# Weighted segment sums of a graph kernel: aligned groups with extra passes, multiplies moved from GpSimd to VectorE, picks shared with ScalarE

## Chip, cores and metric

One core of one Trainium2 chip. The time is device microseconds of one execution of the whole program; lower is better.

## What is computed

Two graph-attention layers over 6250 nodes with 128 features and 206250 edges. The change concerns only how each layer adds up its weighted edge values per node, in the reference the two lines marked below.

```python
h = relu(layernorm(x));  x = x + L0(h, edge_attr, ...)
    # in L0, edges sorted by their node src, 8 heads:
    agg    = segment_sum(a[:, :, None] * v_e, src)            # <- weighted sum, with
    self_c = segment_sum(v_e * self_m[:, None, None], src)    #    weight (self - a)
h = relu(layernorm(x));  x = x + L1(h, ...)
    # in L1, edges sorted by their node dst, 4 heads:
    out = segment_sum(src_feat * w[..., None], dst)           # <- weighted sum
```

## The kernel before, in words

Nodes lie in 49 windows of 128 (`WINDOWS`). Each layer sorts its edges by node into HBM rows; a window's edges begin at a tile of 128 rows. Four tiles (`TILES`) are a group of 512 rows (`GROUP`); there are 415 groups (`GROUPS`). Stages follow each other with a barrier between them: scores and values for each edge, a segment softmax that writes the weights, `weighted_sums`, and the layer's output. `weighted_sums` is called twice: call 1 reads values from `values` and weights from `scores` (8 heads), call 2 values from `by_dst` (512 of 544 bytes a row) and weights from `alphas` (4 heads).

In the stage behind call 1, ScalarE's L1449 and L1455 take their bias or scale from a column of SBUF, L1445 doesn't; VectorE's L1488 and L1511 are instructions of the kinds that choose and weigh are.

A pass of `weighted_sums` handles 512 rows of one window. Because a window need not begin at a group, each window has blocks of its own, which overlap the next window's rows; 451 passes (`SUMS`) cover the worst case. Lists made once, before the sorts, give each pass its start tile (`sum_start`), its window (`sum_window`) and its first node (`sum_first`).

In a pass SyncE loads the start tile's number from SBUF into a register (L1241), waits until the pass 12 before has been summed and issues the values' DMA (L1263, 256 KB). ScalarE's queue does the same for the weights (L1273), which hold the edge's node number as one column (`key`). GpSimd multiplies the values by the head's weight in place (L1284, 128x512). VectorE makes `pick`, four 128x128 matrices of ones and zeros that say which of the window's nodes a row belongs to (choose, L1299, 128x512). TensorE waits for both (L1317, L1318) and adds up pick times values over the four tiles in one of 3 PSUM banks (L1321; a float32 matmul is two records each of weight load and matmul, so 8 per pass). VectorE loads the window's number (L595) and adds the bank to `total` (add, L1310).

`pipelined` (L41) writes each engine's order out: at step t, VectorE does choose(t) and then add(t-2). The first and last passes are written out with constants; between them stands a loop over 12 slots (`WIDE`) whose addresses and wait values are register work. There are 12 slots of values and weights and 4 of picks: choose(t) waits until pass t-4 has been summed.

Of the kernel before, what the change touches and what calls it, by code (L numbers as in the profile page):

```python
# [77 lines left out]
def gnn_kernel(nc, x, src, dst, edge_attr, edge_type, Wq, Wk, Wv, Wek, Wev, Wexp, Wout, bout, W_rel, attn, out):  # L78
# [15 lines left out]
    FULL = TAIL // TILES  # L94
    GROUPS = -(-((P * COLS + WINDOWS * (P - 1)) // P) // TILES)
    SUMS = (P * COLS + WINDOWS * (GROUP - 1)) // GROUP
# [64 lines left out]
    sum_window = [lists[64:65, n * SUMS:(n + 1) * SUMS] for n in range(2)]  # L161
    sum_start = [lists[96:97, n * SUMS:(n + 1) * SUMS] for n in range(2)]
    sum_first = [sb(whole, [P, SUMS]) for _ in range(2)]
# [302 lines left out]
    with ExitStack() as st:  # L466
# [3 lines left out]
        whole_number = sb(st, [P, 2, WINDOWS], I32)  # L470
        blocks_of = sb(st, [P, 2, WINDOWS])
        blocks_upto = sb(st, [P, 2, WINDOWS])
        zero_w = sb(st, [P, WINDOWS])
        diagonal = sb(st, [P, 3, WINDOWS])
        own_upto = sb(st, [P, 3])
        tile_no = sb(st, [P, GROUPS, TILES])
        tile_behind = sb(st, [P, GROUPS, TILES])
        sum_no = sb(st, [P, SUMS])
        sum_behind = sb(st, [P, SUMS])
        ones_of = sb(st, [P, P])  # L480
        spread_start = sb(st, [1, SUMS])
# [12 lines left out]
        with nc.Block() as block:  # L494

            @block.gpsimd
            def _(pool):
                pool.memset(ones_of[:, :], float(P))
                pool.iota(sum_no[:, :], pattern=[[1, SUMS]], base=0, channel_multiplier=0,
                          allow_small_or_imprecise_dtypes=True)  # L500
                pool.iota(tile_no[:, :, :], pattern=[[1, GROUPS * TILES]], base=0, channel_multiplier=0,
                          allow_small_or_imprecise_dtypes=True).then_inc(numbered, 1)

            @block.tensor
            def _(pe):
                for n, (count, keys, _, _, _, _) in enumerate(sorts):
# [5 lines left out]
                    for j in range(TILES):  # L512
# [3 lines left out]
                    nc.tensor.matmul(ps_first[:, 0:SUMS], ones_of[0:WINDOWS - 1, :], sum_behind[0:WINDOWS - 1, :],  # L516
                                     start=True, stop=True)
                    nc.tensor.matmul(ps_total[0:1, 0:SUMS], ones[0:WINDOWS - 1, 0:1], sum_behind[0:WINDOWS - 1, :],
                                     start=True, stop=True)
                    nc.tensor.matmul(ps_before[0:1, 0:SUMS], own_upto[0:WINDOWS, 2:3], sum_behind[0:WINDOWS, :],  # L520
# [3 lines left out]
            def _(dve):  # L524
# [10 lines left out]
                for n, (_, keys, per, base, window, clear) in enumerate(sorts):  # L535
# [5 lines left out]
                    sizes = (P, GROUP)  # L541
                    for m in range(2):
                        v.tensor_scalar(whole_number[:, m, :], edges_of[:, :], float(sizes[m] - 1), None,
                                        ALU.add).then_inc(step, 1)
                        done[0] += 1
                    dve.wait_ge(step, done[0])
                    for m in range(2):
                        v.tensor_scalar(whole_number[:, m, :], whole_number[:, m, :], sizes[m].bit_length() - 1, None,
                                        ALU.arith_shift_right).then_inc(step, 1)
                        done[0] += 1  # L550
                    dve.wait_ge(step, done[0])
                    then(v.tensor_copy(blocks_of[:, :, :], whole_number[:, :, :]))
                    for m in range(2):
                        then(v.tensor_tensor_scan(blocks_upto[:, m, :], blocks_of[:, m, :], zero_w[:, :], 0.0,
                                                  ALU.add, ALU.add))

                    offset = column[:, 0:keys].rearrange("p (w k) -> p w k", k=per)
                    then(v.tensor_tensor(offset[:, :, 0], blocks_upto[:, 0, :], blocks_of[:, 0, :], ALU.subtract))
                    then(v.tensor_scalar(offset[:, :, 0], offset[:, :, 0], float(P), None, ALU.mult))
# [4 lines left out]
                    if clear is not None:  # L564
                        v.tensor_scalar(clear[:, 0:WINDOWS], blocks_upto[0:1, 0, :], 1.0, 0.0, ALU.subtract, ALU.max)
                        v.tensor_scalar(clear[:, WINDOWS:WINDOWS + SPARE_TILES], sum_no[0:1, 0:SPARE_TILES],
                                        blocks_upto[0:1, 0, WINDOWS - 1:WINDOWS], None, ALU.add)


                    then(v.scalar_tensor_tensor(diagonal[:, 2, :], blocks_of[:, 1, :], -float(TILES), blocks_of[:, 0, :],  # L570
                                                ALU.mult, ALU.add))
                    then(v.tensor_scalar(diagonal[:, 2, WINDOWS - 1:WINDOWS], diagonal[:, 2, WINDOWS - 1:WINDOWS], 0.0,
                                         float(TILES * SUMS + TILES_MAX), ALU.mult, ALU.add))
                    v.tensor_tensor(diagonal[:, 2, :], diagonal[:, 2, :], ident[:, 0:WINDOWS], ALU.mult)
                    then(v.tensor_tensor(diagonal[:, 0:2, :], blocks_upto[:, :, :],
                                         ident[:, 0:WINDOWS].unsqueeze(1).to_broadcast([P, 2, WINDOWS]), ALU.mult))
                    then(v.tensor_reduce(own_upto[:, :], diagonal[:, :, :], AX_X, ALU.add))
                    v.tensor_scalar(tile_behind[:, :, :], tile_no[:, :, :], own_upto[:, 0:1], None, ALU.is_ge)
                    v.tensor_scalar(sum_behind[:, :], sum_no[:, :], own_upto[:, 1:2], None, ALU.is_ge).then_inc(mapped, 1)
# [4 lines left out]
                    v.tensor_copy(sum_window[n][:, :], ps_total[0:1, 0:SUMS])  # L584
                    v.tensor_scalar(sum_first[n][:, :], ps_first[:, 0:SUMS], float(P), None, ALU.add)
                    then(v.scalar_tensor_tensor(spread_start[:, :], sum_no[0:1, :], float(TILES), ps_before[0:1, 0:SUMS],
                                                ALU.mult, ALU.add))
                    v.tensor_scalar(sum_start[n][:, :], spread_start[:, :], float(TILES_MAX), None,
                                    ALU.min).then_inc(used, 1)
# [3 lines left out]
    def window_of(engine, window, i):  # L593

        return engine.value_load(window[:, bass.ds(i, 1)], min_val=0, max_val=WINDOWS - 1)  # L595
# [640 lines left out]
    def weighted_sums(total, value_rows, weight_rows, width, heads, key, n):  # L1236

        PICKS = 4

        def start_of(engine, i):  # L1240
            tile = engine.value_load(sum_start[n][:, bass.ds(i, 1)], min_val=0, max_val=TILES_MAX)  # L1241
            return tile * P

        with ExitStack() as st:
            value = sb(st, [P, WIDE, TILES, D])
            weight = sb(st, [P, WIDE, TILES * width])
            pick = sb(st, [P, PICKS, TILES, P])
            ps_sum = [ps(st, [P, 512]) for _ in range(BANKS)]
            loaded = [sem(f"loaded{s}") for s in range(WIDE)]
            weights_loaded = [sem(f"weights_loaded{s}") for s in range(WIDE)]  # L1250
            weighted = sem("weighted")
            pick_ready = sem("pick_ready")
            summed = sem("summed")
            added = sem("added")
            cleared = sem("cleared")
            with nc.Block() as block:

                @block.sync
                def _(sp):
                    def load(i, slot, turn):  # L1260
                        first = start_of(sp, i)
                        wait(sp, summed, i - WIDE + 1)
                        sp.dma_start(value[:, slot, :, :], value_rows[bass.ds(first, GROUP), :].rearrange(  # L1263
                            "(p j) c -> p j c", j=TILES)).then_inc(loaded[slot], 16)

                    pipelined(sp, SUMS, [load], WIDE)

                @block.scalar
                def _(act):
                    def load_weights(i, slot, turn):  # L1270
                        first = start_of(act, i)
                        wait(act, summed, i - WIDE + 1)
                        act.dma_start(weight[:, slot, :], weight_rows[bass.ds(first, GROUP), :].rearrange(  # L1273
                            "(p j) c -> p (j c)", j=TILES)).then_inc(weights_loaded[slot], 16)

                    pipelined(act, SUMS, [load_weights], WIDE)

                @block.gpsimd
                def _(pool):
                    def weigh(i, slot, turn):  # L1280
                        pool.wait_ge(loaded[slot], 16 * (turn + 1))
                        pool.wait_ge(weights_loaded[slot], 16 * (turn + 1))
                        by_head = value[:, slot, :, :].rearrange("p j (h d) -> p j h d", h=heads)
# [541 lines left out]
```

## Time and profile before

| | us |
|---|---|
| median of 3 runs (9830.91 to 9862.46) | 9836.72 |
| the profiled execution | 9847.88 |
| its span, first to last instruction | 9846.3 |
| busy: TensorE / VectorE / GpSimd / ScalarE | 7993.2 / 6833.7 / 6357.0 / 3274.3 |

The two calls of `weighted_sums` run from about 5282 to 5949 us and from 9146 to 9825 us of the span. In all rows engines are called PE (TensorE; PEld its weight loads), DVE (VectorE), ACT (ScalarE), POOL (GpSimd) and SP (SyncE); a q behind the name (SPq, DVEq) is work of that engine's instruction queue alone: register work, loads of registers, issues of DMAs. Such work isn't counted as busy. "sb" is an SBUF tile, "ps" a PSUM tile.

### The profile page before, as it was taken

To read this page: it belongs to the slowest core of one execution; us is meant where nothing else is said; L and a number is where in the kernel's file an instruction comes from. 1 tells how busy PE (TensorE), PEld (TensorE's weight loads), DVE (VectorE), ACT (ScalarE), POOL (GpSimd) and SP (SyncE) were. 2 spreads that over 40 slices of the span, in tenths; PEclk is the share of its full clock that TensorE was granted. 3 is DMA by queue.
4 is the path that set the end of the run, shared out by engine and by line. 5 is a ranking of instruction groups with operands and counts; after the bars stand their busy time and mean duration, and the time that the engine had idled before them with its cause. 6 is when DMAs were issued, how large, how long until landed. Compare 5 with 4: busy or idle time off the path is not lost. (4 is left out here: it accounts for less than half of the span.)

```text
span 9846.3 us, 253964 instructions
## 1 busy us (share of the span) xinstructions
PE 7993.2 (81%) x66907; PEld 7042.7 (72%) x66908; DVE 6833.7 (69%) x12881; ACT 3274.3 (33%) x10678; POOL 6357.0 (65%) x5980
## 2 busy tenths in 40 slices
PE   6989999999979999999604777988888885882677
PEld 4669999999968888888603665977777775551565
DVE  9989999999845555555497994433333333998899
ACT  0137777777733333333221002222222221222000
POOL 1237777777777777777537991777777776001777
PEclk8889999999989999999857998999999998555999
DMA  6843333333368888888705771222222221442777
GB/s 191 249 123 102 103 102 105 105 104 105 105 186 219 219 220 219 220 219 220 206 21 171 201 202 29 59 58 58 58 58 58 58 58 45 23 23 35 185 186 180
DMA packets 2207414, 1253.70 MB, mean 127 GB/s; under 512 B 1125526, under 2 KB 2014699, under 8 KB 2205904
## 3 DMA queue, kind: packets, MB, share of 16 engines
q1 hardware_dynamic: 1191266, 532.29, 21.0%
q0 software_dynamic: 212416, 558.32, 18.4%
q10 hardware_dynamic: 803630, 161.82, 8.1%
q8 instruction: 52, 0.85, 0.0%
q14 instruction: 50, 0.41, 0.0%
HBM read 745.07 MB, written 510.05 MB: 127 GB/s over the span
## 5 line engine op out<-in xcount | busy, mean ns | idle before, releaser
L1564 POOL DMA_INDIRECT by_dst<-sb x1660 | 1681.1, 1013 | 710.5 <-issue 505.4
L693 POOL DMA_INDIRECT by_src<-sb x1612 | 1608.3, 998 | 552.3 <-issue 473.0
L911 POOL DMA_INDIRECT sb<-kv_table,sb x1660 | 1569.6, 946 | 522.3 <-issue 463.5
L1590 PE MATMUL ps<-sb 128*128 x13280 | 1601.4, 279 | 364.5 <-ACT sb L1612 364.0
L1590 PEld LDWEIGHTS ps<-sb 128*128 128x128 f32 x13280 | 1526.3, 190 | 453.7 <-issue 453.7
L1321 PE MATMUL ps<-sb 128*128 128x128 f32 x7216 | 1028.0, 286 | 572.4 <-DVE sb L1299 270.8
L1321 PEld LDWEIGHTS ps<-sb 128*128 128x128 f32 x7216 | 875.8, 192 | 724.4 <-POOL sb L1284 349.4
L1284 POOL TENSOR_TENSOR sb<-sb 128x512 f32<-128x512 f32 x902 | 1195.2, 1346 | 200.2 <-DMA sb<-by_dst 158.9
L788 PE MATMUL ps<-sb 128*128 128x49 f32 (+1 forms) x6448 | 1264.5, 311 | 0.0
L1299 DVE SCALAR_TENSOR_TENSOR sb<-sb 128x512 f32<-128x512 f32 x902 | 1220.0, 1353 | 0.1
L972 DVE TENSOR_TENSOR sb<-sb,ps 128x1024 f32<-128x1024 f32 x415 | 506.8, 1221 | 999.9 <-DMA sb<-kv_table,sb 984.0
L788 PEld LDWEIGHTS ps<-sb 128*128 128x128 f32 x6448 | 1024.0, 201 | 9.1 <-issue 3.3
L1625 DVE TENSOR_SCALAR sb<-sb 128x512 f32<-128x512 f32 x1660 | 695.0, 483 | 399.1 <-ACT sb L1604 319.9
L1002 PE MATMUL ps<-sb 128*128 128x256 f32 x3320 | 820.7, 390 | 114.7 <-DVE sb L972 109.8
L1002 PEld LDWEIGHTS ps<-sb 128*128 128x128 f32 x3320 | 601.8, 191 | 255.1 <-issue 182.8
L718 ACT ACTIVATE sb<-ps 128x245 f32<-128x245 f32 x1612 | 599.7, 372 | 529.9 <-PE ps L772 471.1
L791 PE MATMUL ps<-sb 128*128 128x49 bf16 (+1 forms) x3224 | 699.4, 217 | 0.0
L1631 DVE TENSOR_SCALAR sb<-sb 128x4 f32<-128x4 f32 x415 | 70.5, 170 | 880.8 <-DMA by_dst<-sb 880.8
L772 PE MATMUL ps<-sb 128*128 128x49 bf16 (+1 forms) x3224 | 633.1, 285 | 18.2 <-issue 15.9
L340 DVE TENSOR_TENSOR sb<-sb 128x1024 bf16<-128x1024 bf16 x806 | 639.2, 793 | 0.3 <-PEq L305 0.3
L1099 POOL TENSOR_TENSOR sb<-sb 128x1660 f32<-128x1660 f32 x12 | 63.2, 5265 | 869.2 <-DVE sb L1207 869.2
L1607 ACT ACTIVATE sb<-sb 128x16 f32<-128x16 f32 x415 | 90.3, 218 | 1540.6 <-DMA by_dst<-sb 1540.6
(240 smaller groups left out, 16035.4 us busy)
## 6 DMA issues: line engine op xcount, KB each, us to landing
sb<-values SPq DMA_DIRECT2D x451, 256.0 KB, 3.1
sb<-by_dst SPq DMA_DIRECT2D x451, 256.0 KB, 3.5
by_src<-sb POOLq DMA_DIRECT2D x83, 1360.0 KB
sb<-by_src SPq DMA_DIRECT2D x415, 272.0 KB
values<-sb ACTq DMA_DIRECT2D x415, 256.0 KB
sb<-in_edge_attr SPq DMA_DIRECT2D x381, 256.0 KB
sb<-kv_table,sb POOLq DMA_INDIRECT x1660
by_dst<-sb POOLq DMA_INDIRECT x1660
```

The lines of the kernel that those rows point to most:

```text
L340: nc.vector.tensor_tensor(hot, low[:, bass.ds(i, 1), :, :].rearrange("p a n j -> p (a n j)").unsqueeze(1) .to_broadcast([P, P, 2 * TILES]) ...
L693: pool.indirect_dma_start(by_src[:, :], bass.IndirectOffsetOnAxis(ap=index[:, slot, j:j + 1], axis=0), rows[:, slot, j, :], None, bounds_c ...
L788: nc.tensor.matmul(found_of(slot, n, j), hot_t[:, slot % BANKS, n, j, :], table[:, slot % BANKS, j, keys_of[n]], start=True, stop=False, s ...
L791: last = nc.tensor.matmul(found_of(slot, n, j), same[:, slot % 2, n, j, :], ones_bf[:, 0:width], start=False, stop=True, skip_group_check= ...
L911: pool.indirect_dma_start(kv[:, slot, j, :], None, kv_table[:, :], bass.IndirectOffsetOnAxis(ap=target[:, slot, j:j + 1], axis=0)).then_in ...
L1002: last = nc.tensor.matmul(ps_kv[:, j, :], edge_t[:, slot % BANKS, j * P:(j + 1) * P], w_e[:, :, :].rearrange("p a d -> p (a d)"), start=Tr ...
L1284: pool.tensor_tensor(by_head, by_head, weight[:, slot, :].rearrange("p (j c) -> p j c", j=TILES)[:, :, 0:heads].unsqueeze(3) .to_broadcast ...
L1299: v.scalar_tensor_tensor(pick[:, slot % PICKS, :, :], weight[:, slot, :].rearrange("p (j c) -> p j c", j=TILES)[:, :, key:key + 1] .to_bro ...
L1321: last = nc.tensor.matmul(ps_sum[slot % BANKS][:, 0:D], pick[:, slot % PICKS, j, :], value[:, slot, j, :], start=(j == 0), stop=(j == TILE ...
L1564: pool.indirect_dma_start(by_dst[:, :], bass.IndirectOffsetOnAxis(ap=index[:, slot, j:j + 1], axis=0), rows[:, slot, j, :], None, bounds_c ...
L1590: last = nc.tensor.matmul(ps_feat[slot % 2][:, j, 0:FEAT], pick[:, slot % 2, t, j * P:(j + 1) * P], features[:, bass.ds(w[j], 1), t, :].re ...
L1625: last = v.tensor_scalar(pick[:, slot % 2, t, :], sources[:, slot % BANKS, :], row1[:, t:t + 1], None, ALU.is_equal)
```

## The change

- A pass now takes a group that begins at a multiple of 512 rows (a main pass), so its rows need no list; the window and first node of a main pass are those of the group's first tile. Where a window begins inside a group, an extra pass over that same group adds that window's rows. Passes come in 52 turns (`SUM_TURNS`) of 8 main passes and one extra pass: 468 in all. Extra passes of windows that begin at a group, and the passes past the end, have a first node (`NO_NODE`) that picks nothing.
- GpSimd has no part in it any more: VectorE multiplies (`weigh`). Of the four picks ScalarE makes two, as relu(1 - |count - key + first|), in four instructions; VectorE makes the other two.
- SyncE issues all loads: main passes' weights two passes at a time, without a register load from SBUF; an extra pass's weights and values by a start tile loaded from SBUF.
- There are 9 slots instead of 12, and 3 of picks instead of 4: choose(t) waits until pass t-3 has been summed. VectorE's order at step t is choose(t), weigh(t-1), add(t-3); TensorE waits for one semaphore more. The adds of extra passes take their window from the turn's number, those of main passes load it.
- The stage that makes the lists (L466 to L590) drops those of 451 entries with their matmuls and makes the extra passes' lists with 49- and 52-wide instructions; `total` has 52 windows instead of 49.

Cut to its core:

```diff
-    SUMS = (P * COLS + WINDOWS * (GROUP - 1)) // GROUP
+    MAINS = 8
+    SUM_SLOTS = MAINS + 1
+    SUM_TURNS = -(-GROUPS // MAINS)
+    SUMS = SUM_TURNS * SUM_SLOTS
...
-        PICKS = 4
...
+        PICKS = BANKS
+        BY_ACT = TILES // 2
...
             def _(sp):
                     def load(i, slot, turn):
-                        first = start_of(sp, i)
-                        wait(sp, summed, i - WIDE + 1)
-                        sp.dma_start(value[:, slot, :, :], value_rows[bass.ds(first, GROUP), :].rearrange(
-                            "(p j) c -> p j c", j=TILES)).then_inc(loaded[slot], 16)
+                        if slot == MAINS:
+                            first = sp.value_load(extra_start[n][:, bass.ds(turn, 1)], min_val=0,
+                                                  max_val=(GROUPS - 1) * TILES) * P
+                            wait(sp, summed, i - SUM_SLOTS + 1)
...
+                            return
+                        g = turn * MAINS + slot
+                        last = isinstance(turn, int) and turn == SUM_TURNS - 1
+                        if slot % 2 == 0:
+                            wait(sp, summed, i - SUM_SLOTS + 2)
...
+                            sp.dma_start(weight[:, slot:slot + 2, :],
+                                         pair.rearrange("a p c -> p a c")).then_inc(weights_loaded[slot // 2], 16)
+                        wait(sp, summed, i - SUM_SLOTS + 1)
+                        sp.dma_start(value[:, slot, :, :], value_groups[bass.ds(min(g, GROUPS - 1) if last else g, 1), :, :, :]
+                                     .rearrange("a p j c -> (a p) j c")).then_inc(loaded[slot], 16)
...
+                    def key_of_pick(i, slot, turn):
+                        act.wait_ge(weights_loaded[slot // 2], 16 * (turn + 1))
+                        wait(act, distance_ready, i - BANKS + 1)
+                        a.activation(minus_key[:, slot % BANKS, :], columns(slot)[:, 0:BY_ACT, key], ACT.Identity,
+                                     bias=first_node(slot, turn), scale=-1.0).then_inc(key_ready, 1)
+
+                    def measure(i, slot, turn):
+                        act.wait_ge(key_ready, i + 1)
+                        wait(act, act_pick_ready, i - BANKS + 1)
+                        for j in range(BY_ACT):
+                            last = a.activation(distance[:, slot % BANKS, j, :], count1[:, :], ACT.Abs,
+                                                bias=minus_key[:, slot % BANKS, j:j + 1])
+                        last.then_inc(distance_ready, 1)
+
+                    def choose(i, slot, turn):
+                        act.wait_ge(distance_ready, i + 1)
+                        wait(act, summed, i - PICKS + 1)
+                        a.activation(pick[:, slot % PICKS, 0:BY_ACT, :], distance[:, slot % BANKS, :, :], ACT.Relu,
+                                     bias=ones[:, 0:1], scale=-1.0).then_inc(act_pick_ready, 1)
+
+                    pipelined(act, SUMS, [key_of_pick, measure, choose], SUM_SLOTS)
...
                     def choose(i, slot, turn):
-                        dve.wait_ge(weights_loaded[slot], 16 * (turn + 1))
+                        dve.wait_ge(weights_loaded[slot // 2], 16 * (turn + 1))
                         wait(dve, summed, i - PICKS + 1)
...
+                        v.scalar_tensor_tensor(pick[:, slot % PICKS, BY_ACT:TILES, :],
...
+                    def weigh(i, slot, turn):
+                        dve.wait_ge(loaded[slot], 16 * (turn + 1))
+                        by_head = value[:, slot, :, :].rearrange("p j (h d) -> p j h d", h=heads)
+                        v.tensor_tensor(by_head, by_head,
+                                        columns(slot)[:, :, 0:heads].unsqueeze(3)
+                                        .to_broadcast([P, TILES, heads, D // heads]), ALU.mult).then_inc(weighted, 1)
+
                     def add(i, slot, turn):
-                        w = window_of(dve, sum_window[n], i)
+                        if slot == MAINS:
+                            w = turn
+                        elif isinstance(turn, int):
+                            w = window_of(dve, window, min(turn * MAINS + slot, GROUPS - 1))
+                        else:
+                            w = window_of(dve, window, turn * MAINS + slot)
...
-                    pipelined(dve, SUMS, [choose, None, add], WIDE)
+                    pipelined(dve, SUMS, [choose, weigh, None, add], SUM_SLOTS)
...
                         pe.wait_ge(pick_ready, i + 1)
+                        pe.wait_ge(act_pick_ready, i + 1)
```

## Rows read from the trace of the kernel before

**Rows 1.** Busy time by stage: us, PE, PEld, DVE, ACT, POOL, clock, DMA share, GB/s
```profile
5282.00:5949.00 667.00, 512.39 (x3608) 437.83 (x3608) 665.13 (x903) 0.00 (x0) 658.94 (x451) 0.99 0.71 200
9146.00:9825.00 679.00, 515.61 (x3608) 437.92 (x3608) 675.12 (x903) 0.00 (x0) 536.26 (x451) 0.99 0.75 185
```

**Rows 2.** Groups of instructions in call 1: count | busy us, mean ns | idle before, releaser
```profile
L1284 POOL TENSOR_TENSOR sb<-sb 128x512 f32<-128x512 f32 x451 | 658.9, 1497 | 37.9 <-DMA sb<-values 37.9
L1299 DVE SCALAR_TENSOR_TENSOR sb<-sb 128x512 f32<-128x512 f32 x451 | 605.2, 1342 | 0.0
```

**Rows 3.** Groups of instructions in call 2, the same columns
```profile
L1284 POOL TENSOR_TENSOR sb<-sb 128x512 f32<-128x512 f32 x451 | 536.3, 1194 | 162.3 <-DMA sb<-by_dst 158.9
```

**Rows 4.** Timeline of two passes in call 1: start us, us, engine, line, operation
```profile
5500.31 1.34 DVE L1299 SCALAR_TENSOR_TENSOR sb<-sb 128x512 f32<-128x512 f32 x1
...
5501.77 1.34 DVE L1299 SCALAR_TENSOR_TENSOR sb<-sb 128x512 f32<-128x512 f32 x1
5501.88 0.97 PEld L1321 LDWEIGHTS ps<-sb 128*128 128x128 f32 x8 [0.49 <-DVE sb L1310]
...
5503.04 0.27 DVE L1310 TENSOR_TENSOR sb<-sb,ps 128x128 f32 x1
```

**Rows 5.** Timeline of the end of call 1, written-out passes, GpSimd already done
```profile
5943.16 1.50 POOL L1284 TENSOR_TENSOR sb<-sb 128x512 f32<-128x512 f32 x1
...
5945.33 0.74 DVE L1299 SCALAR_TENSOR_TENSOR sb<-sb 128x512 f32<-128x512 f32 x1
5945.99 0.28 DVE L1310 TENSOR_TENSOR sb<-sb,ps 128x128 f32 x1
5946.19 0.74 DVE L1299 SCALAR_TENSOR_TENSOR sb<-sb 128x512 f32<-128x512 f32 x1
5946.86 0.28 DVE L1310 TENSOR_TENSOR sb<-sb,ps 128x128 f32 x1
5947.48 0.29 DVE L1310 TENSOR_TENSOR sb<-sb,ps 128x128 f32 x1 [0.35 <-PE ps L1321]
5948.37 0.29 DVE L1310 TENSOR_TENSOR sb<-sb,ps 128x128 f32 x1 [0.60 <-PE ps L1321]
```

**Rows 6.** SyncE's queue in call 2: issues in 300 us, then ns min/median/max by kind
```profile
9300.59 298.89 SPq L1263 DMA_DIRECT2D sb<-by_dst  x200
...
L1241 SPq FUSED_REGOPS  x838: 46/152/161, 9155.4 to 9814.6; - x168
L1241 SPq TENSOR_LOAD <-sb x442: 262/268/288, 9155.1 to 9814.3; - x148
L1263 SPq DMA_DIRECT2D sb<-by_dst x442: 542/543/602, 9154.5 to 9813.7; - x148
L1263 SPq FUSED_REGOPS  x442: 46/46/51, 9155.6 to 9814.9; - x148
L1263 SPq MOVE sb<-by_dst x442: 29/29/29, 9155.7 to 9814.9; - x148
```

**Rows 7.** VectorE's queue, loading the window's number in call 1: ns min/median/max
```profile
L595 DVEq FUSED_REGOPS  x862: 57/190/190, 5292.2 to 5929.8; - x173
L595 DVEq TENSOR_LOAD <-sb x437: 298/304/331, 5291.8 to 5929.8; - x146
```

**Rows 8.** Timeline of VectorE in a later stage, no GpSimd work beside it
```profile
5959.49 0.29 DVE L1488 SCALAR_TENSOR_TENSOR sb<-sb 128x128 f32<-128x128 f32 x1
...
5959.70 1.29 DVE L1511 TENSOR_TENSOR sb<-sb 128x512 f32<-128x512 f32 x2
```

**Rows 9.** Timeline of ScalarE in the stage behind call 1
```profile
5999.82 0.27 ACT L1445 ACTIVATE sb<-ps 128x128 f32<-128x128 f32 x1
5999.98 0.30 ACT L1449 ACTIVATE sb<-sb 128x1 f32<-128x1 f32 x1
6001.62 0.40 ACT L1455 ACTIVATE sb<-sb 128x128 f32<-128x128 f32 x1 [1.35 <-DVE sb L1493]
```

**Rows 10.** ScalarE's queue in call 2, weights of one pass, 128 pieces: ns min/median/max
```profile
L1273 ACTq DMA_DIRECT2D sb<-alphas x443: 343/344/615, 9155.0 to 9807.0; - x148
```

More of the change, by code:

```diff
@@ L572, in _ @@
[L572 to L576, printed above, removed]
@@ L580, in _ @@
+                    then(v.scalar_tensor_tensor(extra_first[n][:, 0:WINDOWS], aligned[:, :], NO_NODE,
+                                                extra_first[n][:, 0:WINDOWS], ALU.mult, ALU.add))
+                    v.memset(main_first[n][:, GROUPS:SUM_TURNS * MAINS], NO_NODE)
                     dve.wait_ge(tiles_counted, n + 1)
@@ L1234, in _, with weighted_sums @@
                         dve.wait_ge(total_ready, h + 1)
[L1236 to L1242 removed]
+    def weighted_sums(total, value_rows, weight_rows, width, heads, key, window, n):
+        PICKS = BANKS
+        BY_ACT = TILES // 2
         with ExitStack() as st:
[L1245 to L1246 removed]
+            value = sb(st, [P, SUM_SLOTS, TILES, D])
+            weight = sb(st, [P, SUM_SLOTS, TILES * width])
             pick = sb(st, [P, PICKS, TILES, P])
+            minus_key = sb(st, [P, BANKS, BY_ACT])
+            distance = sb(st, [P, BANKS, BY_ACT, P])
             ps_sum = [ps(st, [P, 512]) for _ in range(BANKS)]
[L1249 to L1250 removed]
+            loaded = [sem(f"loaded{s}") for s in range(SUM_SLOTS)]
+            weights_loaded = [sem(f"weights_loaded{s}") for s in range(MAINS // 2 + 1)]
             weighted = sem("weighted")
             pick_ready = sem("pick_ready")
+            key_ready = sem("key_ready")
+            distance_ready = sem("distance_ready")
+            act_pick_ready = sem("act_pick_ready")
             summed = sem("summed")
@@ L1268, in _ @@
+                        wait(sp, summed, i - SUM_SLOTS + 1)
+                        sp.dma_start(value[:, slot, :, :], value_groups[bass.ds(min(g, GROUPS - 1) if last else g, 1), :, :, :]
+                                     .rearrange("a p j c -> (a p) j c")).then_inc(loaded[slot], 16)
+                    pipelined(sp, SUMS, [load], SUM_SLOTS)
                 @block.scalar
                 def _(act):
[L1270 to L1274, printed above, removed]
@@ L1341, in gnn_kernel @@
     with ExitStack() as sums:
-        total = sb(sums, [P, WINDOWS, D])
-        weighted_sums(total, values, scores, SROW, HE, HE + SRC1, 0)
+        total = sb(sums, [P, SUM_TURNS, D])
+        weighted_sums(total, values, scores, SROW, HE, HE + SRC1, window1, 0)
         with ExitStack() as st:
@@ L1782, in gnn_kernel @@
     with ExitStack() as st:
-        total = sb(st, [P, WINDOWS, D])
-        weighted_sums(total, by_dst[:, 0:D], alphas, ZROW, H1, H1 + Y_DKEY, 1)
+        total = sb(st, [P, SUM_TURNS, D])
+        weighted_sums(total, by_dst[:, 0:D], alphas, ZROW, H1, H1 + Y_DKEY, window2, 1)
         added = sem("added")
@@ L1791, in _ @@
             def _(dve):
-                nc.vector.tensor_tensor(total[:, :, :], total[:, :, :], x_sb[:, :, :], ALU.add).then_inc(added, 1)
+                nc.vector.tensor_tensor(total[:, 0:WINDOWS, :], total[:, 0:WINDOWS, :], x_sb[:, :, :], ALU.add).then_inc(added, 1)
             @block.sync
```

125 lines of the change are left out of this document (59 added, 66 removed).

## Prediction

> **What bounds the kernel now.** I first looked at the whole span in slices, to find the two stages that call `weighted_sums`; then at the busy time in exactly these stretches; then at their groups of instructions; and last at single passes in order of time. The first call takes 667 us, the second 679 [rows 1], 1346 of the 9846 us span. Nothing else in the kernel changes by more than a few us, so the argument is about these 1346 us, which are 2 x 451 passes.
>
> In call 1 VectorE is busy 665 of 667 us [rows 1]. A pass there is one choose (L1299) and one add (L1310), and chooses start at 5500.31 and 5501.77, 1.46 us apart [rows 4]. The choose takes 1342 ns on average [rows 2]. What should catch the eye is the end of the call: when GpSimd's last multiply is over (5943.16 + 1.50 = 5944.66), the same choose takes 0.74 us instead of 1.34 [rows 5]. So nearly half of VectorE's bound is GpSimd beside it, whose L1284 takes 1497 ns here [rows 2] and 1194 in call 2 [rows 3]. Call 2 looks the same on VectorE, but its pace is set elsewhere: SyncE issues 200 loads in 298.89 us, 1.50 us each [rows 6], equal to 679 / 451. The parts of one issue leave no room: the load of the start tile from SBUF (268 ns), its register work (152, 46 and 46 ns), a MOVE (29) and the DMA itself (543) are 1.08 us by duration [rows 6], and the rest of the 1.50 lies in the gaps between them, some 0.05 us each. The sign of it downstream is GpSimd's 158.9 us of waiting for by_dst in call 2 [rows 3].
>
> **The change, part by part.** It makes 52 x 9 = 468 passes per call out of 451.
>
> GpSimd's multiply goes, and with it the slowing of VectorE. VectorE gets the multiply and gives half of the picks to ScalarE. From start to start, a 512-column choose alone takes 5945.33 to 5945.99 = 0.66 us [rows 5], a 128-column instruction of this kind 5959.49 to 5959.70 = 0.21 [rows 8]; 256 columns in between are 0.21 + 0.45/3 = 0.36. The multiply is a 128x512 TENSOR_TENSOR with both inputs in SBUF: two of them in 1.29 us, one alone 0.69 by difference of overlap, so 0.61 from start to start [rows 8]. The add is 5945.99 to 5946.19 = 0.20 [rows 5]. VectorE's data work is 0.36 + 0.61 + 0.20 = 1.17 us a pass.
>
> TensorE does the same matmuls. Its shortest pass is the distance of two adds that wait for it, 5947.48 to 5948.37 = 0.89 us [rows 5]; one more wait per pass, as other hops cost, brings it to about 1.0 to 1.1.
>
> ScalarE was idle here and now does four instructions a pass, all with a bias from a column of SBUF. The nearest rows of that kind are 0.30 us for one column and 0.40 for 128; an instruction starts about 0.11 before its forerunner ends (5999.82 + 0.27 against 5999.98) [rows 9]. Two columns, twice 128 and once 256 (0.40 + 0.10) are 1.60 us without overlap, the upper bound, and 1.60 - 4 x 0.11 = 1.16 with it, which I take, since each instruction's input is made a step earlier. The Trainium skill (ScalarE: Activation LUTs, Rules for kernel authors) would not put relu and the like there but on VectorE. By that rule all picks stay on VectorE, and its pass would be 0.66 + 0.61 + 0.20 = 1.47 us, as long as before; here the rows speak for ScalarE, as long as its 1.16 lies beside VectorE's work.
>
> The transfers: engines were 71% and 75% busy [rows 1], 1.04 us of 1.46 and 1.12 of 1.50 per pass; a pass moves the same bytes as before, so they allow about 1.1.
>
> SyncE's issue loses the tile's load and its register work for the eight main passes (268 + 152 + 46 ns and three or four gaps, about 0.65 us) and gains the weights, once per two passes: between 344 ns, the issue of 128 pieces [rows 10], and 543, that of 512 [rows 6]; a pair has 256 pieces, nearer the lower: 0.40, with its MOVE and register work 0.6, so 0.3 per pass. That is 1.50 - 0.65 + 0.3 = 1.15, an extra pass with both DMAs about 2.0, the mean of nine 1.25 us. Queued behind each wait of SyncE are the later loads of values and weights alike, now in one queue. The Trainium skill (DMA: Bandwidth & Descriptors, Issuing engines are not separate DMA queues) calls the time that a sequencer needs to initiate a DMA usually small beside the DMA. In call 2 the trace disagrees: 1.50 us of issue set the pace.
>
> VectorE's sequencer is a cost that the trace shows only in part: the window's number is loaded in each pass (304 ns, with register work of 57 and 190 [rows 7]). Written-out passes with such a load ran at 5946.86 - 5945.99 = 0.87 us [rows 5], the lower end; 1.46, the pass of the loop before, is the upper. A third instruction with its wait is added, and one pass in nine needs no load: I take 1.2. That it gets to 1.4 belongs to the chain's slow end below.
>
> **What decides is a loop of waits.** There are now 3 pick buffers instead of 4. choose(t) must wait until TensorE has summed pass t-3; the multiply of t-1 stands behind choose(t) in VectorE's queue; and TensorE can't start t-1 before it. So from the multiply of one pass to that of the pass two later runs this chain: multiply's end to TensorE's first weight load, as from the choose's end 5501.65 to 5501.88 = 0.23 us [rows 4]; the matmuls until their add starts, 5501.88 to 5503.04 = 1.16 [rows 4]; from there to the next choose, not seen with an idle VectorE, between 0 (the 1.16 already ends at an add) and another 0.23, and I take 0.23, since register work and a second wait lie in it; choose 0.36; multiply, to its end, 0.69. Together 2.67 us for two passes: **1.335 us a pass**, above every engine's own sum. With the second hop at 0 it is 2.44 / 2 = 1.22; with 0.1 us more on each, 2.87 / 2 = 1.435.
>
> Small parts: the memset of the total is 6% wider (52 windows for 49), and the lists' stage loses a few 451-wide instructions per layer and gains about as many small ones. A few us at most together, of either sign, costed at 0. Nothing hides them: that stage is serial.
>
> **Sum.** Each call: 468 x 1.335 = 625, plus 8 for the filling and emptying (667 - 451 x 1.46), 633 us. Two calls 1266 instead of 1346: -80 us. The profiled execution took 9847.9, so 9768; the runs' median is 11 lower, 9836.7, so **9757 us**.
>
> **Rivals.**
> - *The engines' own sums decide* (25%): waits overlap, and VectorE's 1.17 or SyncE's 1.25 with a little friction give 1.20 us. Two calls 468 x 1.20 x 2 + 16 = 1139: -207, 9630 us. For it: the chain's hops are the least known term. Against it: the buffers were cut from 4 to 3.
> - *ScalarE becomes the bound* (14%), the slower side: if waits on its own semaphores keep its four instructions from overlapping, a pass takes 1.60 us, 2 x 468 x 1.60 + 16 = 1514: +168, 10005 us. The point from which it decides is 1.42 us (2 x 468 x 1.42 = 1330, the old time without filling), so it is enough that 0.26 of the 0.44 us of overlap is lost. For it: a wait on its own previous step stands before three of the four. Against: each waits for a step of the iteration before, long over.
> - *SyncE keeps call 2* (12%): if its waits for `summed`, now two kinds, don't overlap, call 2 stays at 1.50 on 468 passes, 710 us, and call 1 takes 633: -3, 9834 us, the same. By the rule on issuing engines above this can't occur; the 1.50 says that it can.
> - *The change doesn't do what it says*, because VectorE's instructions stay slow without GpSimd beside them (1%): all but excluded by the 0.74.
>
> **How the numbers follow.** The chain has 48%. Its neighbours between 1.39 and 1.45 us are "the same": a measurement of this kernel can tell about 0.3%, 30 us, and 1.388 gives -30. Faster: the forecast's part below 1.388 (46%) and the first rival (25%), 71%. Same: SyncE's rival and the chain's slow end, 15%. Slower: 14%. The range takes the hops' bounds and both nearer rivals: 1.21 us gives 9640, 1.435 us gives 9850. The likeliest case's own range is 9710 to 9800.
>
> **What would show it.** Right: adds about 1.33 us apart in both calls, VectorE idle 0.1 to 0.2 us before a choose and TensorE's start named by the multiply; chooses of 256 columns near 0.44 us, multiplies 0.69. First rival: VectorE without a gap, adds 1.2 apart. Second: ScalarE busy throughout, TensorE's start named by its Relu. Third: ScalarE or VectorE in call 2 waiting for alphas or by_dst. Wrong altogether: a multiply much over 0.7 us, or transfers that land later than the 8 passes of lead allow.

## The result, and the profile after

The changed kernel takes 9685.55 us (median of 4 runs, 9666.38 to 9706.69) beside 9834.34 for the kernel before on the same chip: a ratio of 0.9843, 95% interval 0.9818 to 0.9869. That is 149 us less; 80 were forecast. The profiled execution took 9706.7, its span 9705.1.

The windows of the two calls, with the columns of [rows 1]:

```profile
5271.00:5863.00 592.00, 541.80 (x3744) 454.86 (x3744) 585.15 (x1406) 568.13 (x1872) 0.00 (x0) 0.99 0.77 233
9082.00:9684.00 602.00, 541.57 (x3744) 454.30 (x3744) 588.89 (x1405) 559.97 (x1872) 0.00 (x0) 0.99 0.85 217
```

667 and 679 us have become 592 and 602: 152 us less, which is the whole gain within what runs differ by. Outside the two calls the profiled spans of the kernels below differ among each other by up to 50 us (8471 to 8521), without an edit there; so the calls are compared by their own lengths, and the whole times come second.

The pace of a call is read from its adds: the distance from the first to the last start, over 467. All adds of call 1, then of call 2 (ns min/median/max, first and last start):

```profile
L1349 DVE TENSOR_TENSOR sb<-sb,ps x468: 278/282/289, 5282.4 to 5862.0; 128x128 f32 x156
...
L1349 DVE TENSOR_TENSOR sb<-sb,ps x468: 276/282/290, 9092.8 to 9683.6; 128x128 f32 x156
```

That is 1.241 us a pass in call 1 and 1.265 in call 2, where the forecast had 1.335 in both and before there were 1.46 and 1.50 [rows 4, 6]. VectorE's groups in call 1 (the memset stands ahead of the passes):

```profile
L1335 DVE TENSOR_TENSOR sb<-sb 128x512 f32<-128x512 f32 x468 | 320.5, 685 | 0.0
L1326 DVE SCALAR_TENSOR_TENSOR sb<-sb 128x256 f32<-128x256 f32 x468 | 226.2, 483 | 4.1 <-PE ps L1361 1.6 <-issue 0.3
L1349 DVE TENSOR_TENSOR sb<-sb,ps 128x128 f32 (+1 forms) x468 | 131.7, 281 | 1.0 <-PE ps L1361 1.0
```

Multiply (L1335) and choose (L1326) are what the sum had. Hardly any idle time is booked ahead of the choose, so at first sight no chain of waits holds call 1. This is what the eye must not trust here: an instruction's time overlaps that of its successor (below, 5500.83 + 0.48 is 0.08 us past 5501.23), so a delay shorter than that leaves no idle time. The starts show it:

```profile
5500.63 0.28 DVE L1349 TENSOR_TENSOR sb<-sb,ps 128x128 f32 x1
5500.83 0.48 DVE L1326 SCALAR_TENSOR_TENSOR sb<-sb 128x256 f32<-128x256 f32 x1
5501.23 0.69 DVE L1335 TENSOR_TENSOR sb<-sb 128x512 f32<-128x512 f32 x1
5501.83 0.28 DVE L1349 TENSOR_TENSOR sb<-sb,ps 128x128 f32 x1
5502.10 0.48 DVE L1326 SCALAR_TENSOR_TENSOR sb<-sb 128x256 f32<-128x256 f32 x1
```

Choose to multiply is 0.40, multiply to add 0.60, add to choose 0.20 in one pass and 0.27 in the next. VectorE's data work is 0.40 + 0.60 + 0.20 = 1.20; the rest of the 1.241 stands ahead of the choose, mostly in bits of 0.1 us or less.

SyncE's queue separates the two calls. Its waits in 550 us of call 1, then in 570 us of call 2 (line waited at <- for whom: us in total, times, longest):

```profile
SPq L1283 <- PE ps L1361: 104.5, 149, 1.1
...
SPq L1283 <- PE ps L1361: 0.9, 2, 0.7
```

In call 1 it has time to spare before three in four of the pairs of weights. In call 2, where one issue of values takes 0.55 us instead of 0.33, it waits for almost nothing: SyncE still sets the pace of call 2, at 1.265 us instead of 1.50.

### The profile page after: what moved, and what is told of

Same layout as the page of the kernel before. It is cut to its first block and busy times, and to the rows that moved or that the text cites. A ratio compares the mean times of both kernels' runs of the same rounds, so it can differ in the third digit from the quotient of the medians.

```text
span 9705.1 us, 254262 instructions
## 1 busy us (share of the span) xinstructions
PE 8067.0 (83%) x67171; PEld 7087.9 (73%) x67172; DVE 6663.4 (69%) x13883; ACT 4399.7 (45%) x14422; POOL 5162.3 (53%) x5078
## 5 line engine op out<-in xcount | busy, mean ns | idle before, releaser
L1361 PE MATMUL ps<-sb 128*128 128x128 f32 x7488 | 1083.4, 288 | 364.8 <-DVE sb L1335 297.4
L1335 DVE TENSOR_TENSOR sb<-sb 128x512 f32<-128x512 f32 x936 | 641.1, 685 | 0.0
L1305 ACT ACTIVATE sb<-sb 128x128 f32<-128x128 f32 x1872 | 634.9, 386 | 0.0
L933 ACT ACTIVATE sb<-ps 128x512 f32<-128x512 f32 x415 | 247.8, 597 | 790.7 <-PE ps L1011 788.5
```

The costliest lines, as they stand in the source:

```text
L1305: last = a.activation(distance[:, slot % BANKS, j, :], count1[:, :], ACT.Abs, bias=minus_key[:, slot % BANKS, j:j + 1])
L1335: v.tensor_tensor(by_head, by_head, columns(slot)[:, :, 0:heads].unsqueeze(3) .to_broadcast([P, TILES, heads, D // heads]), ALU.mult).then ...
L1361: last = nc.tensor.matmul(ps_sum[slot % BANKS][:, 0:D], pick[:, slot % PICKS, j, :], value[:, slot, j, :], start=(j == 0), stop=(j == TILE ...
```

## The experiments

Theory after the first reading: VectorE's queue (the load of the window's number and its range check) holds call 1, SyncE's issues call 2. Rivals: the chain of waits of the prediction, the transfers, ScalarE. All results, with us per pass from the adds as above (each ratio is to the kernel before on the same chip):

| kernel | median | ratio to before, 95% | call 1 | call 2 |
|---|---|---|---|---|
| changed | 9685.6 | 0.9843 (0.9818 to 0.9869) | 1.241 | 1.265 |
| e1 no range check | 9675.1 | 0.9824 (0.9803 to 0.9846) | 1.239 | 1.264 |
| e2 weights issued by GpSimd | 9675.9 | 0.9824 (0.9802 to 0.9845) | 1.247 | 1.256 |
| e3 all picks on VectorE | 9870.2 | 1.0027 (1.0013 to 1.0041) | 1.459 | 1.459 |
| e4 GpSimd multiplies | 9657.7 | 0.9818 (0.9790 to 0.9847) | 1.195 | 1.264 |
| e5 multiply ahead of choose | 9686.3 | 0.9832 (0.9804 to 0.9860) | 1.214 | 1.268 |
| e6 = e5 + e1 | 9673.0 | 0.9821 (0.9792 to 0.9850) | 1.195 | 1.266 |
| e7 = e6 + weights in fours | 9726.1 | 0.9887 (0.9859 to 0.9915) | 1.300 | 1.301 |
| e8 = e3 + e4 | 9884.8 | 1.0038 (1.0022 to 1.0055) | 1.455 | 1.444 |
| e9 = e6 + e2 | 9639.8 | 0.9780 (0.9760 to 0.9800) | 1.203 | 1.198 |
| e10 weights singly | 9803.5 | 0.9947 (0.9924 to 0.9969) | 1.242 | 1.508 |
| e11 before + shared picks | 9938.6 | 1.0082 (1.0058 to 1.0105) | 1.577 | 1.586 |

### e1: no range check on the window's number

```diff
-        return engine.value_load(window[:, bass.ds(i, 1), 0], min_val=0, max_val=WINDOWS - 1)
+        return nc.values_load_multi_w_load_instructions(
+            window[:, bass.ds(i, 1), 0], engines=[mybir.EngineType.DVE], min_val=0, max_val=WINDOWS - 1,
+            skip_runtime_bounds_check_because="a count of WINDOWS - 1 comparisons")[1][0]
```

> The changed kernel, but VectorE loads the window's number without the check of its range (the 190 ns register step and the assertion go). Theory A: in call 1 VectorE's instruction queue sets the pace, not its data work (1.20 us) and not the chain of waits over three pick buffers. Then adds come 1.20 us apart instead of 1.241 and call 1 falls from 590 to about 572 us; call 2, which A says is set by SyncE's issue, stays at 601 us. About -18 us in all. Rival B, data work plus friction sets 1.24: no change in either call. Rival C, the chain of waits: no change either.

Call 1 stayed at 1.239, so the theory that VectorE's queue alone holds it fell. What is late instead stands in the timeline of this kernel (L1337 multiply, L1363 TensorE, L1351 add, L1328 choose):

```profile
5504.21 0.69 DVE L1337 TENSOR_TENSOR sb<-sb 128x512 f32<-128x512 f32 x1
...
5504.95 0.97 PEld L1363 LDWEIGHTS ps<-sb 128*128 128x128 f32 x8 [0.34 <-DVE sb L1337]
...
5506.01 0.28 DVE L1351 TENSOR_TENSOR sb<-sb,ps 128x128 f32 x1
...
5506.26 0.48 DVE L1328 SCALAR_TENSOR_TENSOR sb<-sb 128x256 f32<-128x256 f32 x1
...
5506.66 0.68 DVE L1337 TENSOR_TENSOR sb<-sb 128x512 f32<-128x512 f32 x1
```

This is the loop of the prediction. A multiply ends at 5504.21 + 0.69 = 5504.90; TensorE starts 0.05 later; the choose that waits for this sum starts 1.31 after that, and it is late: 0.25 behind the add instead of 0.20. The multiply behind it comes 0.40 later and ends after another 0.68, at 5507.34. 0.05 + 1.31 + 0.40 + 0.68 = 2.44 us for two passes, 1.22 each; in three passes of ten TensorE starts 0.12 behind the multiply instead of 0.05, and the mean of the call is 1.239. The steps of such a loop add up to the time of two passes whether it holds them or not. That it does is shown by e5.

### e5 and e6: the chain taken away, alone and with the check

```diff
-                    pipelined(dve, SUMS, [choose, weigh, None, add], SUM_SLOTS)
+                    pipelined(dve, SUMS, [weigh, choose, None, add], SUM_SLOTS)
```

With it the wait for the weights moves from the choose to the multiply. e6 has the edit of e1 too.

> VectorE's queue gets the multiply of pass i ahead of the choose of pass i - 1, nothing else changes. The chain of waits then runs choose, TensorE, choose of three passes later, without the multiply in it: about 0.40 + 1.1 + two hops, under 2 us for three passes, so it can't bind any more. Theory A (call 1 of the changed kernel, 1.241 us a pass, is held by VectorE's instruction queue with its register load and range check; call 2, 1.265, by SyncE's issues): no change, call 1 590 us, call 2 601. Theory B (the chain of waits through the three pick buffers holds call 1, as the prediction had it, only with shorter hops): call 1 falls to VectorE's data work, 468 x 1.20 + 8 = 570 us; call 2 stays with SyncE.

> Both of the suspects of call 1 at once: the multiply stands first, and the window's number is loaded without the range check. If the queue alone or the chain alone held call 1, this gives what that one experiment gives and no more. If both stand at about 1.24 us and hide each other (theory C, since leaving out the check alone changed nothing), only this one brings call 1 to VectorE's data work, 468 x 1.20 + 8 = 570 us, 20 less than 590. Call 2 stays at SyncE's 1.265 us, 601.

The adds of call 1, of e5 and then of e6:

```profile
L1349 DVE TENSOR_TENSOR sb<-sb,ps x468: 273/280/290, 5282.4 to 5849.4; 128x128 f32 x156
```

```profile
L1351 DVE TENSOR_TENSOR sb<-sb,ps x468: 267/269/289, 5286.1 to 5844.3; 128x128 f32 x156
```

Swapping two stages took call 1 from 1.241 to 1.214 (579.6 us to 567.0 between the first and the last add); without the check as well it fell to 1.195, VectorE's data work. So theory B held in the main, though call 1 stayed 0.014 above the 1.20 that it named until the range check went too; the check, worth nothing alone, is worth 0.019 once the chain is gone. Three things lie within 4% of each other in call 1: the chain at 1.24, the queue at 1.21, the data at 1.195. Call 2 didn't move, as SyncE's bound there says.

### e2, e10, e7: who issues the weights, and in what lots

e2 issues all loads of weights from GpSimd's queue, pairs and extra ones alike:

```diff
-                            sp.dma_start(weight[:, slot:slot + 2, :],
-                                         pair.rearrange("a p c -> p a c")).then_inc(weights_loaded[slot // 2], 16)
...
+                            pool.dma_start(weight[:, slot:slot + 2, :],
+                                           pair.rearrange("a p c -> p a c")).then_inc(weights_loaded[slot // 2], 16)
```

> The changed kernel, but all loads of weights are issued by GpSimd's queue. Theory A: call 2 is paced by SyncE's issue, 11.41 us for nine passes (1.268 a pass); without the weights SyncE needs about 0.75 us a pass, so call 2 falls to VectorE's 1.24, from 601 to about 588 us, and call 1 stays at 590. Rival D, the transfers themselves (85% busy, 217 GB/s in call 2) or their late landing set call 2: it stays at 601 or grows, since issues by GpSimd take longer to land.

SyncE now waits 157.6 us in 550 us of call 2, but call 2 only falls from 1.265 to 1.256 us: something else stands right behind SyncE. By e9 below it is the chain of waits with the range check, which hold call 1 at 1.24. SyncE did pace call 2, as the theory had it, but the expected 1.24 was not reached: the next bound had not been known.

e10 goes the other way, one load of weights per pass:

```diff
-                        if slot % 2 == 0:
-                            wait(sp, summed, i - SUM_SLOTS + 2)
...
+                        sp.dma_start(weight[:, slot, :], weight_groups[bass.ds(min(g, GROUPS - 1) if last else g, 1), :, :]
+                                     .rearrange("a p c -> (a p) c")).then_inc(weights_loaded[slot], 16)
```

> The changed kernel with one load of weights per pass in place of one for a pair. SyncE then issues, for a main pass of call 2, values (0.55 and 0.20 of register work and gaps) and weights (0.35 and 0.20), 1.30 us, and for an extra one 2.4: 1.42 us on the mean of nine. If SyncE's issue holds call 2, call 2 grows from 601 to 468 x 1.42 + 8 = 673 us, as long as before the change; call 1, whose values take 0.34 to issue, stays at 1.09 + 0.09 on SyncE, under the 1.24 of the others, and keeps its 590. Rival: the transfers set call 2, and it stays within 10 us of 601.

Call 1 kept 1.242, call 2 went to 1.508 where 1.42 was expected. SyncE's queue in call 2 (start, us, line, issue):

```profile
9400.21 0.41 SPq L1281 DMA_DIRECT2D sb<-alphas  x1
9400.81 0.55 SPq L1283 DMA_DIRECT2D sb<-by_dst  x1
9401.61 0.41 SPq L1281 DMA_DIRECT2D sb<-alphas  x1
9402.21 0.55 SPq L1283 DMA_DIRECT2D sb<-by_dst  x1
```

A main pass is 1.40 us of issue, not 1.30: the weights' issue takes 0.41 where 0.35 was taken from the extra passes. The 16 engines moved less here (share 0.74) than in the changed kernel (0.85), so the transfers are not the bound. Loading in pairs is worth 1.508 - 1.265 = 0.243 us a pass in call 2, 114 us in all, and nothing in call 1.

e7 loads the weights of four passes at once, on top of e6:

```diff
+                        if slot % 4 == 0:
+                            many = min(4, GROUPS - g) if last else 4
+                            wait(sp, summed, i - SUM_SLOTS + 4)
+                            sp.dma_start(weight[:, slot:slot + many, :], weight_groups[bass.ds(g, many), :, :]
+                                         .rearrange("a p c -> p a c")).then_inc(weights_loaded[slot // 4], 16)
```

> As the one before, and the weights' loads in fours instead of in pairs: SyncE issues 512 pieces once in four passes (0.55 us with 0.2 of register work, 0.19 a pass) instead of 256 pieces in two (0.60, 0.30 a pass). SyncE's mean falls from 1.265 to about 1.17 us. If SyncE's issue is what holds call 2, call 2 falls to VectorE's 1.20 us, 570 us, 30 less than 601, and call 1 stays where the one before has it. If call 2 is held by the transfers or by their landing, it does not fall.

A miss: both calls went to 1.30. SyncE's waits in 550 us of call 1:

```profile
SPq L1285 <- PE ps L1363: 178.3, 94, 2.4
```

VectorE's multiply in the same stretch, and what it waited for:

```profile
L1337 DVE TENSOR_TENSOR sb<-sb 128x512 f32<-128x512 f32 x423 | 289.9, 685 | 35.6 <-DMA sb<-values 33.9
```

With 9 slots, four have to be free before such a load may go, and the values' loads of those passes are queued behind it. They start up to 2.4 us later and land (3.3 us after their issue) when VectorE is already waiting; ScalarE waits 45.6 us in the stretch for the weights themselves. Fewer issues were bought with lead. The issue itself was cheaper than expected, 0.39 us for four passes' weights instead of 0.55, so the price doesn't go by the number of pieces alone.

### e3, e4, e8, e11: which part brings the gain

e3 gives all picks to VectorE (`BY_ACT = 0`, ScalarE's three stages left out); e4 gives the multiply back to GpSimd; e8 does both, so that only the aligned groups and the paired loads, with their 9 slots and 3 buffers of picks, are left of the change. The edit of e4, and then what was expected of e3, of e4 and of e8:

```diff
+                @block.gpsimd
+                def _(pool):
+                    def weigh(i, slot, turn):
+                        pool.wait_ge(loaded[slot], 16 * (turn + 1))
+                        pool.wait_ge(weights_loaded[slot // 2], 16 * (turn + 1))
...
+                    pipelined(pool, SUMS, [weigh], SUM_SLOTS)
...
-                    pipelined(dve, SUMS, [choose, weigh, None, add], SUM_SLOTS)
+                    pipelined(dve, SUMS, [choose, None, None, add], SUM_SLOTS)
```

> The changed kernel, but VectorE makes all four picks and ScalarE none. Theory A: VectorE's data work is 0.66 + 0.60 + 0.20 = 1.46 us a pass and sets both calls: 468 x 1.46 + 8 = 691 us each, +190 us against the changed kernel, about 30 to 45 us more than the kernel before. If anything but VectorE set the pace of the changed kernel by much, the loss would be smaller.

> The changed kernel, but GpSimd multiplies as before; picks stay shared. Theory A: GpSimd beside VectorE slows both. VectorE's choose of 256 columns grows from 0.48 to 0.7 or more, GpSimd's multiply is 1.05 alone and some 1.3 beside it; the pass is GpSimd's, 1.30 to 1.40 us, so call 1 is 615 to 660 us and call 2 the same or more. If the two held each other up completely, 0.44 + 1.05 and the add's share would make 1.50 or more, call 1 over 700 us. Rival: the sharing of picks alone brought the gain: 1.24 as in the changed kernel.

> All picks on VectorE and the multiplies on GpSimd, as before the change; only the aligned groups with extra passes and the paired weights of the change are left. Theory: GpSimd's multiply beside it costs VectorE as much time as the multiply itself would, 0.60 us a pass, whoever does it. Then this runs at 0.66 + 0.20 + 0.60 = 1.46 us a pass in both calls, like the version with all picks on VectorE and no GpSimd (1.461 and 1.460): 695 us a call, about 9870 us. Rival: GpSimd's multiply costs VectorE less when it starts from loads that come earlier (1.20 us in call 2 before), so that call 2 falls to 1.3 us or so, SyncE's pace, 620 us, about 9790 us.

e3 came out as expected: 185 us above the changed kernel. e4 did not. It is no slower than the changed kernel, and its call 1 is 22 us shorter, at 1.195. VectorE's choose in call 1 of e3, e8 (both 512 columns) and e4 (256), and GpSimd's multiply in e4:

```profile
L1298 DVE SCALAR_TENSOR_TENSOR sb<-sb 128x512 f32<-128x512 f32 x468 | 358.1, 765 | 1.3 <-PE ps L1332 1.1
```

```profile
L1310 DVE SCALAR_TENSOR_TENSOR sb<-sb 128x512 f32<-128x512 f32 x468 | 626.9, 1340 | 0.0
```

```profile
L1338 DVE SCALAR_TENSOR_TENSOR sb<-sb 128x256 f32<-128x256 f32 x468 | 502.3, 1074 | 1.1 <-PE ps L1366 1.1
...
L1323 POOL TENSOR_TENSOR sb<-sb 128x512 f32<-128x512 f32 x468 | 560.1, 1234 | 39.6 <-DMA sb<-values 39.6
```

GpSimd beside it lengthens a choose by 1340 - 765 = 575 ns and 1074 - 483 = 591 ns, whatever its width; the multiply takes VectorE 0.60 us from start to start when it does it itself. So the move of the multiply is neutral for VectorE's sum: 1.459 against 1.455 with all picks (e3, e8), 1.20 against 1.195 with half (data work, e4). e4 is ahead in call 1; with the multiply out of VectorE's queue the chain of waits doesn't run through it, and that queue has an instruction less, but which of the two it is was not tried. e8 came out as expected, and shows that aligned groups and paired loads alone make the kernel 0.4% slower: call 2 is then held by VectorE and GpSimd at 1.444, and 17 passes more are made.

e11 has the reverse, the kernel before with shared picks alone:

```diff
-                    pipelined(act, SUMS, [load_weights], WIDE)
+                    pipelined(act, SUMS, [load_weights, None, None, None, key_of_pick, measure, choose], WIDE)
```

> The kernel before with only the picks shared: ScalarE chooses half, and keeps the issue of the weights' loads, singly and with a loaded start, in the same queue; GpSimd still multiplies; no aligned groups, no extra passes. In call 1 VectorE and GpSimd could now run 1.20 us a pass, 451 x 1.20 + 8 = 549 us. Theory: ScalarE's queue can't do both in that time: its data work is 1.17 us, and each load stops the queue for its issue (0.34) with a register load and check (about 0.5), so that a pass takes 1.5 to 2.0 us and the kernel is as slow as before or slower, 0 to +400 us. Call 2 stays at SyncE's 1.50 in any case, 679 us. Rival: the register work hides under ScalarE's data work; then a pass of call 1 takes about 1.2 to 1.3 us, and the kernel is 80 to 120 us faster than before, all of it in call 1.

It is 81 us slower than before: 1.577 us a pass in call 1, and 1.586 in call 2, where SyncE's 1.50 was expected. ScalarE's first step in call 1:

```profile
L1291 ACT ACTIVATE sb<-sb 128x2 f32<-128x2 f32 x451 | 133.6, 296 | 185.3 <-issue 184.4 <-PE ps L1354 0.5
```

184.4 us of its idle time are booked as issue, which is time in which the engine waits for nothing that the profile shows: the register load (0.28 us), its check and the DMA's issue (0.34) stand between the instructions, as the theory had it. Neither half of the change gains alone. The shared picks need the weights' loads off ScalarE's queue. With these loaded singly by SyncE (e10) the kernel is 0.5% faster than before, in pairs 1.6%; how SyncE would do with a start tile for every pass was not tried.

### e9: the three limits lifted together

> The three things that stand at 1.24 to 1.27 us a pass, each lifted by what was tried before: the multiply ahead of the choose (chain of waits), the window's number without the range check (VectorE's queue), the weights' loads issued by GpSimd (SyncE's issues). If these are all, both calls fall to VectorE's data work, 1.195 us: 468 x 1.195 + 8 = 567 us each, call 1 some 23 and call 2 some 34 us shorter than in the changed kernel, 9630 us in all. If call 2 stays above 590 us although SyncE has gaps, something else holds it (the landing of the transfers, which move 0.85 of what the DMA engines can). GpSimd's issue takes 0.71 us for a pair: it could also land the weights too late, seen as ScalarE's wait for them.

The edits are those of e1, e2 and e5. The adds of both calls, and the window of call 2:

```profile
L1365 DVE TENSOR_TENSOR sb<-sb,ps x468: 267/277/289, 5281.5 to 5843.4; 128x128 f32 x156
...
L1365 DVE TENSOR_TENSOR sb<-sb,ps x468: 268/278/294, 9045.6 to 9605.2; 128x128 f32 x156
```

```profile
9035.00:9606.00 571.00, 531.20 (x3744) 455.18 (x3744) 566.70 (x1406) 552.90 (x1872) 178.41 (x260) 0.99 0.86 228
```

1.203 and 1.198 us a pass, VectorE busy 566.7 of 571 us: its data work is the bound in both calls. The calls are 574 and 571 us long (567 expected), and the kernel takes 9639.8 us, a ratio of 0.978 (0.976 to 0.980) to before. It beats both kernels; the interval lies below that of the changed kernel. That lifting SyncE's limit moved call 2 by 0.009 us in e2 and by 0.068 between e6 and e9 shows again that the chain (with the range check) and SyncE stood one behind the other.

## Why the prediction was right in sign and half in size

- **VectorE's data work, 1.17 us**: measured 1.20. The choose of 256 columns is 0.40 from start to start, where 0.36 was interpolated; multiply 0.60 and add 0.20 as taken. That the slowing by GpSimd goes and the multiply comes instead, nearly cancelling, was in the sum; e4 and e8 show it.
- **ScalarE, 1.16 us with overlap**: measured 1.17, from one first step to the next in the changed kernel:

```profile
5503.23 0.28 ACT L1298 ACTIVATE sb<-sb 128x2 f32<-128x2 f32 x1
...
5504.40 0.28 ACT L1298 ACTIVATE sb<-sb 128x2 f32<-128x2 f32 x1
```

The waits on its own earlier steps cost it nothing; the rival of 1.60 us is out. The Trainium skill (ScalarE: Activation LUTs, Rules for kernel authors) would keep such work on VectorE; the 1.47 us worked out for that is 1.459 in e3, and here it costs 185 us.

- **SyncE, 1.25 us**: measured 1.265 in call 2, without waits. The rival that SyncE keeps call 2 was right on who decides and wrong on the price, since its waits overlapped. The Trainium skill (DMA: Bandwidth & Descriptors, Issuing engines are not separate DMA queues) calls the time to initiate a DMA usually small beside the DMA; in e10 it was worth 114 us.
- **VectorE's sequencer, 1.2 us**: measured 1.214, if what is left in e5 is taken for it.
- **The step that was mis-sized: the first hop of the chain, "multiply's end to TensorE's first weight load, as from the choose's end 5501.65 to 5501.88 = 0.23 us" [rows 4].** In call 1 of the changed kernel it is 0.05 us in seven passes of ten and 0.12 in most of the others, 0.08 on the mean. The one pass that it was read from was not the usual one. In call 1 of the kernel before, TensorE starts 0.06 to 0.07 us behind the choose's end in 338 of 451 passes, and 0.22 or more behind it in 110. Two passes further on in the same timeline:

```profile
5503.24 1.34 DVE L1299 SCALAR_TENSOR_TENSOR sb<-sb 128x512 f32<-128x512 f32 x1
...
5504.51 0.27 DVE L1310 TENSOR_TENSOR sb<-sb,ps 128x128 f32 x1
5504.65 0.97 PEld L1321 LDWEIGHTS ps<-sb 128*128 128x128 f32 x8 [0.34 <-issue]
```

The choose ends at 5504.58 and TensorE starts 0.07 later, while the add is still running. So TensorE waits for the choose, as the prediction had it, and the bracket of the row at 5501.88 misleads: it names the add (L1310) because that updated a semaphore last, but by the code a pass waits for the add of three passes before. In the pass with 0.23, TensorE's wait for the pick (L1318) is over at 5501.74; a register step of its own queue (L75, 5501.80 to 5501.83) stands between that and the weight load. The distance held work of TensorE's queue beside the hop. The other terms of the loop measured 1.33 together (1.16 + 0.23 = 1.39 forecast), 0.40 (0.36) and 0.69 (0.69), so that the loop is 2.50 where 2.67 was forecast, and 0.15 of the difference is this hop. With 0.08 in its place the prediction's own sum is 0.08 + 1.16 + 0.23 + 0.36 + 0.69 = 2.52, 1.26 us a pass; the stage is then 468 x 1.26 + 8 = 598 us (592 measured).
- **One chain for both calls**: at 1.335 it stood above everything; at the measured 1.24 it decides call 1 alone, and call 2's 1.265 is SyncE's. The result, 1.241 and 1.265, lies between the forecast and the first rival (1.20), whose condition, that only VectorE's own sum decides, is met in both calls in e9 alone.

Of the signs that were named, multiplies of 0.69 came, and TensorE's start named by the multiply:

```profile
5500.77 0.97 PEld L1361 LDWEIGHTS ps<-sb 128*128 128x128 f32 x8 [0.28 <-DVE sb L1335]
```

Adds 1.33 us apart and VectorE idle 0.1 to 0.2 us before a choose did not come: that idle time is 4.1 us in all of call 1. The time lies in the stated range because that was drawn to take in the nearer rivals; the likeliest case's own range, 9710 to 9800, missed it.

The small parts costed at 0 can't be told from the variation outside the calls.

## What to carry to other kernels

A hop is read from many passes, not from one, and the bracket of a waiting row is held against the code: it names the last event of any semaphore that is waited for, and that need not be the one that the wait needed. When several bounds lie within a few per cent, lifting one shows little, and a group's idle time shows nothing: compare starts, and lift them together. In a loop through an engine's queue, see which of its instructions the wait really needs behind it: a swap of two stages took the chain away without a byte more of buffers.

## What was not expected of the hardware

GpSimd's multiply beside VectorE's choose costs VectorE 0.58 to 0.59 us, as if VectorE did it itself, and both instructions are booked for nearly the whole pass: 1074 and 1234 ns in a pass of 1.195 us (e4), 1340 and 1498 in one of 1.455 (e8). They look parallel and hold each other up. In both the pass is the choose by itself, from start to start, and 0.80 more: 0.40 + 0.80 = 1.20 and 0.66 + 0.80 = 1.46. With nothing but VectorE's memset beside it, at the start of call 1 of the kernel before, the multiply takes less:

```profile
5285.19 1.06 POOL L1284 TENSOR_TENSOR sb<-sb 128x512 f32<-128x512 f32 x1 [37.35 <-DMA sb<-values]
```

The Trainium skill (SBUF — State Buffer, Who interferes with whom) says that these two engines share a pair of ports under an exclusive lock, and that a VectorE instruction with two SBUF inputs contends with a GpSimd one that reads SBUF. That the two contend is what the sums show. That one shuts out the other for its whole length is not: 1.06 + 0.40 would be 1.46 us a pass in e4, and it is 1.195.

An issue of a DMA is far from free where one queue does all of it: 0.33 us for the values of call 1, 0.55 for those of call 2 (512 pieces), 0.41 for a pair of weights in call 2, each with about 0.2 us of register work and gaps around it; and in e11 the same work, put between ScalarE's instructions, added 0.4 us to each pass that its data work alone would have done in 1.17.
